# Three of eight one-hots by lane or row made on GpSimd in the sort's placement and in the build of a graph kernel

## Chip, cores and metric

The kernel runs on 1 core of one Trainium2 chip. The metric is the device time of one execution in microseconds, lower is better. TensorE is written PE in the profile (its weight load PEld), VectorE DVE, ScalarE ACT, GpSimd POOL, SyncE SP.

## What is computed

```
x: 3125 nodes x 256;  50000 edges (src, dst), both below 3125
x = x + graph_conv_3_layers(layernorm(x), src, dst)   # sums over edges, by dst
x = x + mixture_16_experts_top2(layernorm(x))
x = x + graph_attention_4_heads(layernorm(x), src, dst)
x = x + mixture_8_experts_top2(layernorm(x))
```

The edges are the same in all layers. The part that matters here stands at the very start: the edges are sorted into chunks of 128 by bucket (a window of 128 source nodes and one of four groups of 800 target nodes, 100 buckets), and from the sorted chunks a table `counts` is built, which holds for every pair of nodes how many edges join them. The convolutions then are dense products with this table.

## The kernel before

The stages of the kernel stand in blocks, one after the other; within a block each engine has its own list of instructions and they meet in semaphores. Two blocks are touched.

`place_edges` (L535 to L719) sorts. The edges lie as 125 partitions of 400 columns. After the keys, the counts of the buckets and the ranks of the edges (L594 to L646), each edge has a position: a chunk (0 to 495) and a lane in it (0 to 127). L647 to L650 split the position, and the *placement* (L651 to L659, L680 to L687, L712 to L719) moves each edge's number there by matrix products. For each of the 400 columns:

- VectorE compares the numbers 0 to 127 (`iota_h`, 16 bits) with the lane of each partition's edge, which gives a one-hot of 128 lanes, `lane_hot` (L656), and compares the numbers 0 to 495 with its chunk and multiplies by the edge's target, `chunks` (L658);
- ScalarE multiplies the lane one-hot by a power of two that carries the source, `lane_p` in bfloat16 (L686);
- TensorE multiplies the two, 128 x 125 by 125 x 496, and adds up in one bank of PSUM (L716).

Columns are handled in batches of eight, with two halves of each buffer: a half is written again when `used` says that TensorE is through with it (L653, L683). GpSimd has nothing to do in this block.

`count_edges` (L738 to L837) is the *build*. For each of the 496 chunks VectorE makes a one-hot by row within the window, `rows` (128 wide, L770), and one by number within the group, `numbers` (800 wide, L772); TensorE multiplies them in two halves of 400 columns (L800) and adds up in one of four regions of PSUM, the bucket's. ScalarE copies a finished bucket out and clears its region (L813, L814, L817), and SyncE stores it (L825). GpSimd reads, for each batch of eight chunks, from `need` how many regions must have been released before each four chunks, waits for that and grants them to TensorE (L777 to L780, L725); TensorE waits for the grant every fourth chunk (L796). `numbers` has 16 buffers, `rows` has two halves of eight.

```
dve.tensor_scalar(lane_hot[:, n % 2, r, :], k.iota_h[0:EP, 0:P], lane[:, one], None,
                  ALU.is_equal).then_inc(lane_ready, 1)                                # L656
dve.tensor_scalar(rows[:, n // batch % 2, n % batch, :], k.iota_h[:, 0:P], s.row[:, n:n + 1], None,
                  ALU.is_equal).then_inc(row_ready, 1)                                 # L770
```

Three other places are mentioned below. The experts' sort (`sort_whole`, L416 to L503) does the same for the mixtures in smaller form: VectorE makes five lane one-hots in one operation (L455) and then five by chunk (L458), while GpSimd multiplies the five of L455 by a part of the number (L471). `gat_finish` (L1962 on) has VectorE work on five pieces (L1993, L1994) beside GpSimd's subtraction of 1 from x (L1977). The setup (L236 to L250) fills constants on GpSimd.

Of the kernel before, what the change touches and what calls it, by code (L numbers as in the profile page):

```python
# [20 lines left out]
F32 = mybir.dt.float32  # L21
F16 = mybir.dt.float16
BF16 = mybir.dt.bfloat16
# [3 lines left out]
ALU = mybir.AluOpType  # L27
# [3 lines left out]
P = 128  # L31
# [5 lines left out]
EP = 125  # L37
# [497 lines left out]
def place_edges(k, s, jobs):  # L535
# [10 lines left out]
    with ctx:  # L546
        chain, hot_ready, totals, counted, based, col_ready, col_moved, past_ready, mapped, ranked, picked = (
            sem(n) for n in ("chain", "hot_ready", "totals", "counted", "based", "col_ready", "col_moved", "past_ready",
                             "mapped", "ranked", "picked"))
        lane_ready, scaled, chunk_ready, used, placed = (  # L550
            sem(n) for n in ("lane_ready", "scaled", "chunk_ready", "used", "placed"))
        batch = 8
        at = s.free

        def edges(dt=F32):
# [14 lines left out]
        col_i, col_j = wide([EM], I32)[0:BUCKETS, :], wide([EM], I32)[0:BUCKETS, :]  # L570
        col = wide([2, EM], F16)[0:BUCKETS]
        past = wide([EC])[0:BUCKETS, :]
        lane_hot, lane_p = wide([2, batch, P], F16)[0:EP], wide([2, batch, P], BF16)[0:EP]
        assert at <= E0 * 2048
        chunks = room(k, 0, [2, batch, EC], F16)[0][0:EP]
        small = sb("small", [P, 8])
# [15 lines left out]
        def _(dve):  # L592
# [54 lines left out]
            link(dve.tensor_scalar(int_b, int_a, 7, None, ALU.logical_shift_right))  # L647
            link(dve.tensor_copy(chunk, int_b))
            link(dve.tensor_scalar(int_b, int_a, 127, None, ALU.bitwise_and))
            link(dve.tensor_copy(lane, int_b))  # L650
            for n in range(batches):  # L651
                if n >= 2:
                    dve.wait_ge(used, n - 1)  # L653
                for r in range(batch):
                    one = slice(n * batch + r, n * batch + r + 1)
                    dve.tensor_scalar(lane_hot[:, n % 2, r, :], k.iota_h[0:EP, 0:P], lane[:, one], None,  # L656
                                      ALU.is_equal).then_inc(lane_ready, 1)
                    dve.tensor_scalar(chunks[:, n % 2, r, :], k.iota_h[0:EP, 0:EC], chunk[:, one], part_a[:, one],  # L658
                                      ALU.is_equal, ALU.mult).then_inc(chunk_ready, 1)  # L659
            dve.wait_ge(placed, 1)  # L660
# [18 lines left out]
        @block.scalar  # L679
        def _(act):  # L680
            for n in range(batches):
                if n >= 2:
                    act.wait_ge(used, n - 1)  # L683
                for r in range(batch):
                    act.wait_ge(lane_ready, n * batch + r + 1)
                    act.activation(lane_p[:, n % 2, r, :], lane_hot[:, n % 2, r, :], ACT.Copy,  # L686
                                   scale=power[:, n * batch + r:n * batch + r + 1].bitcast(F32)).then_inc(scaled, 1)  # L687

        @block.tensor
        def _(pe):  # L690
            for b in range(BUCKETS):
                pe.wait_ge(hot_ready, b + 1)
                last = pe.matmul(sum_t, k.column[0:EP, BUCKETS - 1 - b:2 * BUCKETS - 1 - b], s.hot[0:EP, b, :],
                                 start=(b == 0), stop=(b == BUCKETS - 1))
            last.then_inc(totals, 1)
            pe.wait_ge(counted, 1)
            pe.matmul(base_ps, k.before[B, B], count, start=True, stop=True)
            pe.matmul(ends_ps, k.upto[B, B], count, start=True, stop=True).then_inc(based, 1)
            pe.wait_ge(past_ready, 1)
            pe.matmul(owner_ps, k.ones[B, 0:1], past, start=True, stop=True)  # L700
            pe.matmul(win_ps, third, past, start=True, stop=True)
            pe.matmul(group_ps, coef[B, :], past, start=True, stop=True)
            pe.matmul(row_ps, ends, k.ident[B, B], start=True, stop=True).then_inc(mapped, 1)
            pe.wait_ge(col_moved, 32)
            for b in range(BUCKETS):
                if b >= 2:
                    pe.wait_ge(picked, b - 1)
                pe.matmul(ranks[b % 2], k.upto_x[0:EP + 2, 0:EP], s.hot[0:EP + 2, b, :], start=True,
                          stop=True).then_inc(ranked, 1)
            pe.wait_ge(picked, BUCKETS)  # L710
            pe.matmul(slot, k.zero_h[:, 0:P], k.iota_h[:, 0:EC], start=True, stop=False, skip_group_check=True)
            for n in range(EM):  # L712
                h, r = n // batch % 2, n % batch
                pe.wait_ge(chunk_ready, n + 1)
                pe.wait_ge(scaled, n + 1)
                last = pe.matmul(slot, lane_p[:, h, r, :], chunks[:, h, r, :], start=False, stop=False, skip_group_check=True)  # L716
                if r == batch - 1:
                    last.then_inc(used, 1)
            pe.matmul(slot, k.zero_h[:, 0:P], k.iota_h[:, 0:EC], start=False, stop=True, skip_group_check=True).then_inc(placed, 1)  # L719
# [18 lines left out]
def count_edges(k, s, counts):  # L738
# [7 lines left out]
    nc, ps = k.nc, k.ps  # L746
    ctx, sem, sb = phase(k, "counts")
    with ctx:
        row_ready, number_ready, built, full, copied, staged, evacuated, granted = (
            sem(n) for n in ("row_ready", "number_ready", "built", "full", "copied", "staged", "evacuated", "granted"))  # L750
        STAGES = 4
        stored = [sem(f"stored{j}") for j in range(STAGES)]
        batch, W = 8, GROUP + 4
        numbers, at = room(k, 0, [2 * batch, W], F16)
        rows, at = room(k, at, [2, batch, P], F16)
        stage, at = room(k, at, [STAGES, GROUP], U16)
        assert at <= E0 * 2048
        table = counts.rearrange("(p w) d -> p w d", w=TILES)
# [5 lines left out]
        @block.vector  # L764
        def _(dve):
            dve.memset(numbers[:, :, GROUP:GROUP + 1], 1.0).then_inc(number_ready, 1)
            for n in range(EC):
                if n >= 2 * batch and n % batch == 0:
                    dve.wait_ge(built, n - batch)
                dve.tensor_scalar(rows[:, n // batch % 2, n % batch, :], k.iota_h[:, 0:P], s.row[:, n:n + 1], None,  # L770
                                  ALU.is_equal).then_inc(row_ready, 1)
                dve.tensor_scalar(numbers[:, n % (2 * batch), 0:GROUP], k.iota_h[:, 0:GROUP], s.number[:, n:n + 1], None,  # L772
                                  ALU.is_equal).then_inc(number_ready, 1)

        @block.gpsimd
        def _(pool):
            for b in range(batches):  # L777
                for need in chunk_values(k, pool, s.need, 2 * b, 2, 1, BUCKETS):
                    pool.wait_ge(evacuated, need)
                    pool.sem_inc(granted, 1)  # L780

        @block.tensor
        def _(pe):
# [5 lines left out]
            for n in range(EC):  # L789
                if n % batch == 0:  # L790
                    here = at
                    if n + batch < EC:
                        at = region_offsets(k, pe, s.bank, n + batch, batch)
                pe.wait_ge(row_ready, n + 1)
                pe.wait_ge(number_ready, n + 2)
                if n % 4 == 0:  # L796
                    pe.wait_ge(granted, n // 4 + 1)
                for j in range(2):
                    width = HALF + j
                    last = pe.matmul(flat[:, bass.ds(here[n % batch] + j * 512, width)], rows[:, n // batch % 2, n % batch, :],  # L800
                                     numbers[:, n % (2 * batch), j * HALF:j * HALF + width], start=False, stop=False,
                                     skip_group_check=True)
                last.then_inc(built, 1)
# [1296 lines left out]
```

## Time and profile before

| | us |
|---|---|
| median of 3 runs | 2975.31 |
| lowest, highest | 2972.49, 2977.40 |
| profiled execution, time | 2974.32 |
| profiled execution, span | 2972.6 |

| engine | busy us | share of the span |
|---|---|---|
| TensorE matmul | 2301.2 | 77% |
| TensorE weight load | 1762.9 | 59% |
| VectorE | 1746.1 | 59% |
| ScalarE | 795.2 | 27% |
| GpSimd | 840.3 | 28% |

The span is the time from the first to the last instruction of one execution that the hardware profiler recorded. The busy time of an engine is the time in which it had at least one instruction under way; its instructions overlap somewhat, so the mean duration of a kind can be longer than the distance from one start to the next. Idle time is put down to the instruction that ended it. Register, branch and semaphore instructions do not count as busy.

### The profile page before, as it was taken

The page shows a single profiled execution, that of the slowest core. Times are in us where ns is not written, and L with a number is a line of the kernel's source. Part 1 is how long each engine was busy: PE and PEld are TensorE (multiplying, and loading weights), DVE is VectorE, ACT ScalarE, POOL GpSimd, SP SyncE. Part 2 cuts the span into 40 slices and gives each one's busy share as a digit, 9 for nine tenths or more (in the row PEclk, how much of TensorE's full clock was granted, in tenths as well). Part 3 has the DMA queues.
Part 4 walks back from the last instruction along what each step waited for, and adds up shares of the span by engine and source line. Part 5 has one row for each costly group of instructions (what it writes and reads, how often), then busy time and mean ns, then how long its engine had stood idle before and what let it go on. Part 6 is the DMA issues. An engine that isn't in the chain of part 4 may idle for free. (4 is left out here: it accounts for less than half of the span.)

```text
span 2972.6 us, 51662 instructions
## 1 busy us (share of the span) xinstructions
PE 2301.2 (77%) x14159; PEld 1762.9 (59%) x14160; DVE 1746.1 (59%) x5311; ACT 795.2 (27%) x2253; POOL 840.3 (28%) x851
## 2 busy tenths in 40 slices
PE   6777888669999999994499943688788777239994
PEld 3211333358887887884499812566566665228982
DVE  7999999853332322225633356577777765763334
ACT  0388677331111110002333321111111110233331
POOL 0000000030001000000322270777777773223216
PEclk7699999899999999995699956788988877559995
DMA  3000122234332434316222220411111146002224
GB/s 72 1 1 1 65 93 95 73 100 120 111 110 87 122 86 120 100 45 219 87 71 71 58 83 13 142 29 29 29 29 29 29 26 17 32 15 73 68 60 131
DMA packets 203709, 203.91 MB, mean 69 GB/s; under 512 B 46680, under 2 KB 178604, under 8 KB 203564
## 3 DMA queue, kind: packets, MB, share of 16 engines
q1 hardware_dynamic: 171660, 138.93, 15.3%
q0 software_dynamic: 31904, 63.15, 11.0%
q8 instruction: 79, 1.29, 0.2%
q14 instruction: 66, 0.54, 0.1%
HBM read 139.86 MB, written 61.63 MB: 68 GB/s over the span
## 5 line engine op out<-in xcount | busy, mean ns | idle before, releaser
L1047 PE MATMUL ps<-big 128*128 128x256 bf16 (+1 forms) x5625 | 636.1, 274 | 18.6 <-DMA big<-convs_held 18.6
L1047 PEld LDWEIGHTS ps<-big 128*128 128x128 f16 x5625 | 550.8, 98 | 93.1 <-DMA big<-convs_held 19.5
L1852 POOL DMA_INDIRECT gat_sum_msg<-gat_table,gat_sum_idx x496 | 473.9, 955 | 229.2 <-issue 148.5
L1886 PE MATMUL ps<-big,gat_sum_hot 128*128 128x260 f32 x992 | 320.0, 476 | 127.7 <-DVE big L1942 127.4
L1886 PEld LDWEIGHTS ps<-big,gat_sum_hot 128*128 128x128 f32 x992 | 215.0, 234 | 208.7 <-DVE big L1942 174.6
L1942 DVE TENSOR_TENSOR big<-big,ps 128x260 f32 x496 | 210.8, 425 | 72.3 <-issue 37.9
L800 PE MATMUL ps<-big 128*128 128x400 f16 x992 | 210.4, 338 | 35.9 <-DVE big L770 23.0
L1602 PEld LDWEIGHTS ps<-moe_experts_x_t,moe_experts_w 128*128 128x128 f32 x1920 | 226.7, 194 | 4.8 <-issue 1.8
L1602 PE MATMUL ps<-moe_experts_x_t,moe_experts_w 128*128 128x128 f32 x1920 | 227.3, 277 | 1.0 <-DVE moe_experts_x_t L1555 1.0
L1613 PE MATMUL ps<-big,moe_experts_hid_t 128*128 x960 | 217.8, 380 | 3.9 <-ACT moe_experts_hid_t L1538 3.9
L1538 ACT ACTIVATE moe_experts_hid_t<-ps,moe_b_t 128x128 f32<-128x128 f32 x480 | 137.2, 370 | 272.4 <-PE ps L1602 272.3
L1517 POOL DMA_INDIRECT moe_experts_rows<-xn_table,moe_experts_idx x120 | 129.2, 1077 | 284.6 <-ACT moe_experts_idx L1543 246.9
L772 DVE TENSOR_SCALAR big<-iota_h,slots_number 128x800 f16<-128x800 f16 x496 | 206.2, 416 | 0.0
L686 ACT ACTIVATE big<-big 125x128 bf16<-125x128 f16 x400 | 160.6, 402 | 138.7 <-DVE big L656 106.8
L1613 PEld LDWEIGHTS ps<-big,moe_experts_hid_t 128*128 128x128 f32 x960 | 177.7, 190 | 27.2 <-issue 5.5
L800 PEld LDWEIGHTS ps<-big 128*128 128x128 f16 x992 | 95.1, 96 | 151.4 <-issue 105.5
L993 POOL DMA_DIRECT2D pieces<-big x75 | 59.7, 961 | 442.2 <-DVE big L1126 423.4
L716 PE MATMUL ps<-big 125*128 125x496 f16 x400 | 149.0, 375 | 45.9 <-ACT big L686 10.7
L1559 DVE COPY moe_experts_w<-big 128x1024 f32 x124 | 86.1, 694 | 156.9 <-PE ps L1602 152.0
L1820 ACT COPY big<-ps 128x512 f32<-128x512 f32 x124 | 68.2, 588 | 408.1 <-PE ps L1869 408.0
L1878 PEld LDWEIGHTS ps<-big 128*128 128x128 f32 x992 | 147.1, 230 | 34.7 <-issue 31.9
L1178 DVE SCALAR_TENSOR_TENSOR convs_v<-ps,deg_in,conv_b 128x256 f32<-128x256 f32 x75 | 36.3, 484 | 219.5 <-PE ps L1047 218.2
(341 smaller groups left out, 3177.6 us busy)
## 6 DMA issues: line engine op xcount, KB each, us to landing
big<-counts SPq DMA_DIRECT2D x120, 480.0 KB, 4.8
counts<-big SPq DMA_DIRECT2D x100, 200.0 KB, 1.9
big<-in_L_ffn_w SPq DMA_DIRECT2D x8, 2048.0 KB, 14.8
y_table<-moe_experts_y SPq DMA_DIRECT2D x120, 128.0 KB, 2.0
pieces<-big POOLq DMA_DIRECT2D x75, 192.0 KB, 2.6
big<-in_L_ffn_W SPq DMA_DIRECT2D x4, 2048.0 KB, 19.2
gat_sum_msg<-gat_table,gat_sum_idx POOLq DMA_INDIRECT x496, 2.4
xn_table<-moe_gate_xn SPq DMA_DIRECT2D x50, 128.0 KB, 1.7
```

Of the source, the lines that this page charges most:

```text
L686: act.activation(lane_p[:, n % 2, r, :], lane_hot[:, n % 2, r, :], ACT.Copy, scale=power[:, n * batch + r:n * batch + r + 1].bitcast(F32)) ...
L716: last = pe.matmul(slot, lane_p[:, h, r, :], chunks[:, h, r, :], start=False, stop=False, skip_group_check=True)
L772: dve.tensor_scalar(numbers[:, n % (2 * batch), 0:GROUP], k.iota_h[:, 0:GROUP], s.number[:, n:n + 1], None, ALU.is_equal).then_inc(number_ ...
L800: last = pe.matmul(flat[:, bass.ds(here[n % batch] + j * 512, width)], rows[:, n // batch % 2, n % batch, :], numbers[:, n % (2 * batch), ...
L1047: last = pe.matmul(sums[u % 2][:, 0:width], adj[:, jj % 2, w, i * P:(i + 1) * P], part[:, n % 2, q, w, 0:width], start=(w == 0 and q == 0) ...
L1538: last = act.activation(hid_t[:, r % 2, f * P:(f + 1) * P], ps[:, 4 + r % 2, f * P:(f + 1) * P], func, bias=moe.b1_t[:, bass.ds(mine[r], 1 ...
L1602: last = pe.matmul(ps[:, 4 + r % 2, f * P:(f + 1) * P], w1[:, r % 2, h * FF + f * P:h * FF + (f + 1) * P], x_t[:, r % 2, h * P:(h + 1) * P ...
L1613: last = pe.matmul(ps[:, 6 + r % 2, 0:D], hid_t[:, r % 2, f * P:(f + 1) * P], w2[:, :, f * D:(f + 1) * D], start=(f == 0), stop=(f == KF - 1))
L1852: pool.indirect_dma_start(out=msg[:, g, c, :], out_offset=None, in_=table[:, :], in_offset=bass.IndirectOffsetOnAxis(ap=idx[:, g, c:c + 1] ...
L1878: last = pe.matmul(left[:, c * HEADS:(c + 1) * HEADS], hot_t[:, g % 2, c, :], rows[:, bass.ds(windows[c], 1), HD + HEADS:GW], start=True, ...
L1886: pe.matmul(sums[c], hot[:, g, c, :], val[:, g % 2, c, :], start=True, stop=True).then_inc(summed, 1)
L1942: dve.tensor_tensor(here, here, sums[c], ALU.add).then_inc(added, 1)
```

## The change

In the placement, of each batch of eight columns VectorE makes the lane one-hots of the first five (`own = 5`), ScalarE scales those five, and GpSimd makes the scaled one-hot of the last three in one operation each, straight into `lane_p`. In the build VectorE makes the row one-hots of the first five chunks of a batch and GpSimd those of the last three, in a buffer of its own with four batches (`ROWS = 4`), two batches ahead of its grants. Chunk and number one-hots stay on VectorE, all eight. TensorE's products are the same. A new semaphore, `located`, tells GpSimd that the lanes are there.

```
 # place_edges
-        lane_hot, lane_p = wide([2, batch, P], F16)[0:EP], wide([2, batch, P], BF16)[0:EP]
+        lane_hot, lane_p = wide([2, own, P], F16)[0:EP], wide([2, batch, P], BF16)[0:EP]
-            link(dve.tensor_copy(lane, int_b))
+            dve.tensor_copy(lane, int_b).then_inc(located, 1)
+            dve.wait_ge(located, 1)
...
+                    if r < own:
+                        dve.tensor_scalar(lane_hot[:, n % 2, r, :], k.iota_h[0:EP, 0:P], lane[:, one], None,
+                                          ALU.is_equal).then_inc(lane_ready, 1)
...
-                for r in range(batch):
-                    act.wait_ge(lane_ready, n * batch + r + 1)
+                for r in range(own):
+                    act.wait_ge(lane_ready, n * own + r + 1)
...
+        @block.gpsimd
+        def _(pool):
+            pool.wait_ge(located, 1)
+            for n in range(batches):
+                if n >= 2:
+                    pool.wait_ge(used, n - 1)
+                for r in range(own, batch):
+                    one = slice(n * batch + r, n * batch + r + 1)
+                    pool.tensor_scalar(lane_p[:, n % 2, r, :], k.iota_h[0:EP, 0:P], lane[:, one], power[:, one].bitcast(F32),
+                                       ALU.is_equal, ALU.mult).then_inc(pooled, 1)
...
-                pe.wait_ge(scaled, n + 1)
+                if r < own:
+                    pe.wait_ge(scaled, n // batch * own + r + 1)
+                else:
+                    pe.wait_ge(pooled, n // batch * (batch - own) + r - own + 1)
 # count_edges
-        rows, at = room(k, at, [2, batch, P], F16)
+        rows, at = room(k, at, [2, own, P], F16)
+        pool_rows, at = room(k, at, [ROWS, batch - own, P], F16)
...
+                if n % batch < own:
+                    dve.tensor_scalar(rows[:, n // batch % 2, n % batch, :], k.iota_h[:, 0:P], s.row[:, n:n + 1], None,
+                                      ALU.is_equal).then_inc(row_ready, 1)
...
+            def make_rows(b):
+                if b >= ROWS:
+                    pool.wait_ge(built, (b - ROWS + 1) * batch)
+                for r in range(own, batch):
+                    n = b * batch + r
+                    pool.tensor_scalar(pool_rows[:, b % ROWS, r - own, :], k.iota_h[:, 0:P], s.row[:, n:n + 1], None,
+                                       ALU.is_equal).then_inc(pooled, 1)
+
+            make_rows(0)
+            make_rows(1)
             for b in range(batches):
                 for need in chunk_values(k, pool, s.need, 2 * b, 2, 1, BUCKETS):
                     pool.wait_ge(evacuated, need)
                     pool.sem_inc(granted, 1)
+                if b + 2 < batches:
+                    make_rows(b + 2)
...
-                pe.wait_ge(row_ready, n + 1)
+                b, r = n // batch, n % batch
+                if r < own:
+                    pe.wait_ge(row_ready, b * own + r + 1)
+                    row = rows[:, b % 2, r, :]
+                else:
+                    pe.wait_ge(pooled, b * (batch - own) + r - own + 1)
+                    row = pool_rows[:, b % ROWS, r - own, :]
```

## Rows read from the trace of the kernel before

**Rows 1.** Busy us of PE, PEld, DVE, ACT, POOL, clock, by stretch
```profile
40.00:70.00 30.00, 23.29 (x43) 7.09 (x41) 22.10 (x42) 0.00 (x0) 0.00 (x0) 0.50 0.04 3
...
114.19:306.82 192.63, 148.44 (x399) 38.23 (x399) 192.63 (x800) 160.45 (x400) 0.00 (x0) 0.98 0.00 1
...
312.00:560.14 248.14, 212.25 (x998) 95.87 (x998) 248.14 (x993) 166.68 (x297) 0.00 (x0) 0.99 0.23 82
```

**Rows 2.** Groups by line in the placement: busy us, mean ns | idle before
```profile
L658 DVE TENSOR_SCALAR big<-iota_h,big 125x496 f16<-125x496 f16 x400 | 158.1, 395 | 0.0
...
L656 DVE TENSOR_SCALAR big<-iota_h,big 125x128 f16<-125x128 f16 x400 | 96.3, 241 | 0.0
...
L686 ACT ACTIVATE big<-big 125x128 bf16<-125x128 f16 x400 | 160.6, 402 | 138.7 <-DVE big L656 106.8
...
L716 PE MATMUL ps<-big 125*128 125x496 f16 x398 | 148.3, 375 | 45.7 <-ACT big L686 10.7
```

**Rows 3.** The same view in the build
```profile
L772 DVE TENSOR_SCALAR big<-iota_h,slots_number 128x800 f16<-128x800 f16 x496 | 206.2, 416 | 0.0
...
L770 DVE TENSOR_SCALAR big<-iota_h,slots_row 128x128 f16<-128x128 f16 x496 | 120.0, 242 | 0.6 <-PEq L546 0.6
...
L800 PE MATMUL ps<-big 128*128 128x400 f16 x496 | 169.0, 341 | 35.9 <-DVE big L770 23.0 <-DVE big L772 11.8
...
L817 ACT CAST ps<-zero_h 128x802 f32<-128x802 f16 x99 | 82.3, 832 | 8.8 <-ACT row_sums L814 0.4
...
L813 ACT CAST big<-ps 128x800 uint16<-128x800 f32 x100 | 82.3, 823 | 78.4 <-SPq L832 77.7
```

**Rows 4.** Timeline of VectorE in the placement: start us, duration us
```profile
140.20 0.24 DVE L656 TENSOR_SCALAR big<-iota_h,big 125x128 f16<-125x128 f16 x1
140.36 0.40 DVE L658 TENSOR_SCALAR big<-iota_h,big 125x496 f16<-125x496 f16 x1
140.68 0.24 DVE L656 TENSOR_SCALAR big<-iota_h,big 125x128 f16<-125x128 f16 x1
```

**Rows 5.** Timeline of VectorE in the build
```profile
360.01 0.25 DVE L770 TENSOR_SCALAR big<-iota_h,slots_row 128x128 f16<-128x128 f16 x1
360.17 0.43 DVE L772 TENSOR_SCALAR big<-iota_h,slots_number 128x800 f16<-128x800 f16 x1
360.51 0.25 DVE L770 TENSOR_SCALAR big<-iota_h,slots_row 128x128 f16<-128x128 f16 x1
```

**Rows 6.** L458 by itself (ns min/median/max), and the sort's timeline
```profile
L458 DVE TENSOR_SCALAR moe_sort_chunks<-iota_h,moe_chunk x100: 224/228/1296, 1425.5 to 2668.5; 128x64 f16<-128x64 f16 x50, 128x56 f16<-128x56 f16 x50
...
1428.07 0.38 DVE L458 TENSOR_SCALAR moe_sort_chunks<-iota_h,moe_chunk 128x64 f16<-128x64 f16 x2
...
1428.21 1.40 DVE L458 TENSOR_SCALAR moe_sort_chunks<-iota_h,moe_chunk 128x64 f16<-128x64 f16 x2
...
1428.32 1.26 POOL L471 TENSOR_TENSOR moe_sort_both<-moe_sort_lane_hot,moe_part_b 128x640 f16<-128x640 f16 x1 [1.23 <-DVE moe_sort_lane_hot L455]
```

**Rows 7.** Three lines of the later graph stage by themselves (ns min/median/max)
```profile
L1977 POOL TENSOR_SCALAR x_sb<-x_sb x5: 3472/4217/4412, 2526.6 to 2542.8; 128x1280 f32<-128x1280 f32 x5
...
L1993 DVE TENSOR_TENSOR big<-big,gat_finish_inv x5: 1485/1494/4275, 2529.6 to 2552.3; 128x1280 f32<-128x1280 f32 x5
...
L1994 DVE TENSOR_TENSOR big<-big,gat_finish_b x5: 1491/1494/4162, 2531.2 to 2553.8; 128x1280 f32<-128x1280 f32 x5
```

**Rows 8.** Timeline of GpSimd in the setup
```profile
1.09 0.29 POOL L237 TENSOR_SCALAR_AFFINE_SELECT ident<-ones 128x128 f32<-128x128 f32 x1
...
2.62 0.25 POOL L246 IOTA iota<- 128x128 f32 x1
...
2.94 0.55 POOL L247 IOTA iota_f<- 128x496 f32 x1
```

**Rows 9.** L725 by itself, on GpSimd's queue in the build
```profile
L725 POOLq TENSOR_LOAD <-slots_need x62: 507/514/794, 311.9 to 539.2; - x62
...
L725 POOLq FUSED_REGOPS  x124: 147/147/195, 312.6 to 540.0; - x124
```

More of the change, by code:

```diff
@@ L549, in place_edges @@
                              "mapped", "ranked", "picked"))
-        lane_ready, scaled, chunk_ready, used, placed = (
-            sem(n) for n in ("lane_ready", "scaled", "chunk_ready", "used", "placed"))
-        batch = 8
+        located, lane_ready, scaled, pooled, chunk_ready, used, placed = (
+            sem(n) for n in ("located", "lane_ready", "scaled", "pooled", "chunk_ready", "used", "placed"))
+        batch, own = 8, 5
         at = s.free
@@ L655, in _ @@
                     one = slice(n * batch + r, n * batch + r + 1)
-                    dve.tensor_scalar(lane_hot[:, n % 2, r, :], k.iota_h[0:EP, 0:P], lane[:, one], None,
-                                      ALU.is_equal).then_inc(lane_ready, 1)
+                    if r < own:
+                        dve.tensor_scalar(lane_hot[:, n % 2, r, :], k.iota_h[0:EP, 0:P], lane[:, one], None,
+                                          ALU.is_equal).then_inc(lane_ready, 1)
                     dve.tensor_scalar(chunks[:, n % 2, r, :], k.iota_h[0:EP, 0:EC], chunk[:, one], part_a[:, one],
@@ L748, in count_edges @@
     with ctx:
-        row_ready, number_ready, built, full, copied, staged, evacuated, granted = (
-            sem(n) for n in ("row_ready", "number_ready", "built", "full", "copied", "staged", "evacuated", "granted"))
-        STAGES = 4
+        row_ready, pooled, number_ready, built, full, copied, staged, evacuated, granted = (
+            sem(n) for n in ("row_ready", "pooled", "number_ready", "built", "full", "copied", "staged", "evacuated", "granted"))
+        STAGES, ROWS, own = 4, 4, 5
         stored = [sem(f"stored{j}") for j in range(STAGES)]
@@ L769, in _ @@
                     dve.wait_ge(built, n - batch)
-                dve.tensor_scalar(rows[:, n // batch % 2, n % batch, :], k.iota_h[:, 0:P], s.row[:, n:n + 1], None,
-                                  ALU.is_equal).then_inc(row_ready, 1)
+                if n % batch < own:
+                    dve.tensor_scalar(rows[:, n // batch % 2, n % batch, :], k.iota_h[:, 0:P], s.row[:, n:n + 1], None,
+                                      ALU.is_equal).then_inc(row_ready, 1)
                 dve.tensor_scalar(numbers[:, n % (2 * batch), 0:GROUP], k.iota_h[:, 0:GROUP], s.number[:, n:n + 1], None,
@@ L799, in _ @@
                     width = HALF + j
-                    last = pe.matmul(flat[:, bass.ds(here[n % batch] + j * 512, width)], rows[:, n // batch % 2, n % batch, :],
+                    last = pe.matmul(flat[:, bass.ds(here[r] + j * 512, width)], row,
                                      numbers[:, n % (2 * batch), j * HALF:j * HALF + width], start=False, stop=False,
```

## The prediction

> **What bounds the kernel now.** The spans came first: the kernel's stages are separate blocks, so each of the two changed stretches lengthens or shortens the kernel by its own length, if nothing later in it is the bound. The row of busy time by stretch [rows 1] is then the one to read: the placement's loop lasts 192.6 us and the build's 248.1 us, and in both VectorE is busy for the whole stretch (192.63 of 192.63, 248.14 of 248.14), while TensorE is at 148 and 212, ScalarE at 160 and 167, and GpSimd at 0. The groups by line say the same from the side of idle time: the VectorE lines L656, L658, L770 and L772 have 0.0 to 0.6 us of idle time before them [rows 2, 3]; TensorE and ScalarE are the ones that wait for them (35.9 us of TensorE's in the build). So VectorE's pace is the length of both loops, 441 of 2973 us.
>
> That pace is not the mean duration, since VectorE's instructions overlap: L656 shows 241 ns and L658 395 ns, but they start 0.16 and 0.32 us apart [rows 4]. 192.63 us over 400 edge columns is 0.482 us a pair. In the build a pair starts every 0.50 us, 0.16 for the row one-hot and 0.34 for the number [rows 5], and 248.14 over 496 chunks is 0.500. The operation to be moved costs VectorE 0.16 us each time, not 0.24.
>
> **What the change removes.** Three of eight L656 leave VectorE, 50 batches x 3 = 150, and three of eight L770, 62 x 3 = 186. Together 336 x 0.16 = 53.8 us: 24.0 in the placement, 29.8 in the build. ScalarE also loses 150 of its 400 L686, 0.40 us each [rows 2], which is worth nothing, as it has 32 us free in that stretch. Were this all, a batch would cost VectorE 3.37 instead of 3.85 us in the placement and 3.52 instead of 4.00 in the build, with TensorE next at 212 us of busy time in the build [rows 1] against a loop of 218. TensorE would then be close to it, but behind it.
>
> **What it adds.** 336 GpSimd TENSOR_SCALARs of 128 16-bit elements, with one or two scalars read per partition. GpSimd was empty, so their own time is not on the path. Does VectorE still run at its pace beside them? The trace has the answer for the same form of VectorE instruction, in the experts' sort. L458 is a TENSOR_SCALAR that compares iota_h with a scalar per partition, 16 bits in and out, as L656 and L770 are. It has a median of 228 ns and a maximum of 1296 [rows 6]. Two of them in a row take 0.38 us from the first start to the last end, so their starts are 0.15 apart. The two that begin at 1428.21 take 1.40 us, and beside the second of them, from 1428.32, stands a GpSimd operation of 1.26 us (L471) [rows 6]. Thus 1.40 - 0.38 = 1.02 us of VectorE's time went to an operation of 1.26 us: 0.24 less than its duration, or 0.81 of it. That this is no single case is seen from the maximum, 1296 ns, 1.07 over the median. In a later stage another pair shows it with other operations: the VectorE L1993 and L1994 of 1280 elements take 1.49 us each when nothing runs beside them, and 4.16 to 4.28 beside L1977, a GpSimd TENSOR_SCALAR [rows 7]; 2.67 to 2.79 us more each, and L1977's too go from 3.47 to 4.2. They alternate. So a GpSimd operation holds VectorE up for most of its own duration, and costs nothing only if it is very short.
>
> How long is one of 128 elements? No row shows it. From below: the select of 128 elements took 0.29 us, the iota 0.25 [rows 8]. By size: iotas of 128 and 496 elements differ by 0.30 us, so 0.15 us is fixed; L1977 at its shortest is 3.47 us for 1280, 2.7 ns an element [rows 7], so 0.35 for 128, and 0.15 + 0.35 = 0.50 us. From above: that L471's 1.26 us hardly depends on its 640 elements, or that two scalars per partition cost as much as its second input. I take 0.50, since L1977 is the one row of the same operation. What VectorE loses is then 0.50 - 0.24 = 0.26 us by the constant reading of L458, or 0.81 x 0.50 = 0.40 by the proportional one. I take the middle, 0.33 us for each.
>
> The sum, for each moved one-hot: -0.16 + 0.33 = +0.17 us. Placement 150 x 0.17 = +25.5, build 186 x 0.17 = +31.6, together +57 us. The profiled execution took 2974.3 us around its span of 2972.6; 2974.3 + 57 = 3031, and as it lies 1 us below the median of the runs shown, I predict 3032 us (+1.9%).
>
> Bounds. If the operation is as short as the select, 0.29 us, and VectorE loses 0.29 - 0.24 = 0.05, the sum is 336 x (0.05 - 0.16) = -37 us: 2938. If nothing is lost, -54: 2921. If it takes 1.26 and costs 1.02, it is 336 x 0.86 = +289: 3264. Halfway between 0.29 and 1.26 is 0.78, which costs 0.54 to 0.63, say 0.59, and so 336 x 0.43 = +144: 3119.
>
> Two rules of the Trainium skill bear on these two numbers, one each way. Its page "SBUF — State Buffer", section "Who interferes with whom", says that VectorE in its two-port modes and GpSimd take one shared pair of ports in turn, the loser being blocked for the whole of the other's instruction. By that the loss would be the full estimated 0.50 us, and the sum 336 x 0.34 = +114; the sort's row shows 1.02 of 1.26 and is what I use. Its page "GPSIMD Engine Reference", section "4.1 Engine selection", has GpSimd at roughly line rate for one-input operations; that would make ours, as an estimate, 0.15 us fixed and 0.11 of work, below the select, and the change a gain. L1977 with its 2.7 ns an element disagrees, so that rule has only the chance that I give the short operation below.
>
> **What is late next.** In the placement GpSimd waits for `used` as the others do and can work a batch ahead (two halves of lane_p). Three operations at 0.50, each waiting for up to one VectorE operation (0.32), are 2.5 us of a batch that now takes about 3.85 + 0.51 = 4.4; it isn't late. Nothing is queued behind its waits there. In the build its grants for TensorE are queued behind the rows of the batch after next: a batch now has three operations (2.5 us) and the load of two numbers, 0.51 and twice 0.15 us [rows 9], 3.3 of 4.5 us. Its rows have four buffers and run two batches ahead, so TensorE finds them done. A grant can be late by the three operations when the release of a region by ScalarE (L817 and L813, 0.83 + 0.82 us a bucket [rows 3]) came late already; TensorE then stands for a microsecond, and VectorE, which may be up to 16 numbers ahead, goes on. I put that at nothing; without this cover it would be 62 x 0.5 = 31 us at most.
>
> **The rivals.**
> *GpSimd's operations don't slow VectorE.* For: the four lines' instructions are short, with 0.16 us starts, and ours reads one tensor where L471 reads two. Against: L1977 also reads one, and blocks. -54: about 2921.
> *They do, but are short* (up to 0.37 us, loss below 0.14): between -37 and -6, 2938 to 2969. For: the select at 0.29 [rows 8]. Against: L1977's rate.
> *Within 0.2%*: loss of 0.14 to 0.18 us.
> *GpSimd is slow and becomes the bound.* From about 1.1 us each, three make over 3.3 us and, with the waits for VectorE and the load, over 4.5 a batch; VectorE stands 0.9 us for each by then: 336 x 0.74 = +250, about 3225. For: no row of 128 elements with scalars per partition. Against: nothing in 128 elements asks for it.
> *TensorE's clock falls.* It is granted 1.00 in nearly all of both loops and 0.50 in the stretch of ranks ahead of them [rows 1], where TensorE also waits at each step. If the build's slower pace brought it to 1.2 GHz, a chunk's 801 columns would need 0.67 us against 0.54 forecast, 496 x 0.13 = +64 on top: about 3096. Against: TensorE's share falls only from 85% (212 of 248) to about 76% (212 of 280).
>
> **How the numbers follow.** Forecast (loss 0.18 to 0.7 us, slower by 6 to 180) 0.62; no contention 0.10; short operation 0.11; within 0.2% 0.04; GpSimd the bound 0.08; clock 0.05. 0.2%, or 6 us, is about what a measurement of this kernel can tell from no change. Faster 0.21, same 0.04, slower 0.75. The range from 2935 to 3140 leaves out the case without contention and costs above 0.8 us.
>
> **What would show it.** In the changed kernel's groups, the GpSimd TENSOR_SCALARs have a mean near 0.5 us (longer where they wait); the mean of VectorE's lines rises above 241/395 and 242/416 ns, with a maximum near 0.7, at three instructions in each batch; the placement's loop lasts 218 us and the build's 280, with VectorE still without idle time. I am wrong if VectorE's durations don't change (then the loops are 169 and 218), if GpSimd's spans are near 0.3 or near 1 us, or if VectorE shows idle time before L656 or L770, as then GpSimd or TensorE sets the pace.

## The result and the profile after

The changed kernel takes 2960.17 us (median of 5 runs, 2959.35 to 2962.87) against 2975.31 before; the ratio is 0.9953 with a 95% interval of 0.9938 to 0.9967. So it is 15 us faster, where 57 us slower was forecast. The profiled execution took 2962.64 us, its span is 2960.9.

The busy time by stretch for the two loops, to be read against [rows 1] (length, then busy us of PE, PEld, DVE, ACT, POOL, the granted clock):

```profile
114.88:296.00 181.12, 138.38 (x399) 38.33 (x399) 181.12 (x650) 98.57 (x250) 155.00 (x150) 0.98 0.00 1
300.93:546.47 245.54, 197.78 (x997) 97.03 (x997) 238.66 (x807) 165.77 (x297) 222.61 (x186) 0.97 0.23 83
```

The placement's loop went from 192.6 to 181.1 us, the build's from 248.1 to 245.5. In the placement VectorE is still busy throughout. In the build it is not: 238.66 of 245.54. GpSimd is busy for 155.00 and 222.61 us, not for the 75 and 93 that 0.50 us an operation would give.

The groups by line of the changed kernel, over both loops, to be read against [rows 2, 3] (busy us, mean ns | idle time before, and what ended it). L658 and L660 are the old L656 and L658, L788 and L790 the old L770 and L772, L836 the old L800; L699 and L800 are GpSimd's new operations:

```profile
L800 POOL TENSOR_SCALAR big<-iota_h,slots_row 128x128 f16<-128x128 f16 x186 | 222.6, 1214 | 20.2 <-ACT ps L853 9.8 <-POOLq L546 8.4 <-PE ps L836 2.0
L790 DVE TENSOR_SCALAR big<-iota_h,slots_number 128x800 f16<-128x800 f16 x496 | 200.5, 434 | 0.0
L836 PE MATMUL ps<-big 128*128 128x400 f16 x496 | 171.4, 346 | 47.8 <-DVE big L788 16.1 <-DVE big L790 15.1 <-POOL big L800 14.5
...
L660 DVE TENSOR_SCALAR big<-iota_h,big 125x496 f16<-125x496 f16 x400 | 155.9, 419 | 0.0
L699 POOL TENSOR_SCALAR big<-iota_h,big 125x128 bf16<-125x128 f16 x150 | 155.0, 1042 | 132.6 <-DVE big L650 110.1 <-PE ps L732 22.5
...
L788 DVE TENSOR_SCALAR big<-iota_h,slots_row 128x128 f16<-128x128 f16 x310 | 91.6, 296 | 7.5 <-PE ps L836 6.9 <-PEq L546 0.6
...
L658 DVE TENSOR_SCALAR big<-iota_h,big 125x128 f16<-125x128 f16 x250 | 69.3, 277 | 0.0
```

Four readings. VectorE's lines are longer than before, 277 for 241 and 419 for 395 ns in the placement, 296 for 242 and 434 for 416 in the build, so GpSimd does disturb it. But it is a matter of some 20 to 50 ns on each, and no instruction stretches as L458 did: L788's maximum is 386 ns, L790's 526. GpSimd's operations take 1.04 and 1.21 us. And in the build there are two new kinds of waiting: TensorE waits 14.5 us for GpSimd's rows, and VectorE, before L788, 6.9 us for TensorE to set numbers free. The two lines by themselves (ns min/median/max):

```profile
L800 POOL TENSOR_SCALAR big<-iota_h,slots_row x186: 593/828/2667, 300.9 to 534.5; 128x128 f16<-128x128 f16 x186
...
L788 DVE TENSOR_SCALAR big<-iota_h,slots_row x310: 234/305/386, 300.9 to 544.9; 128x128 f16<-128x128 f16 x155
```

And how one of the long GpSimd operations looks beside VectorE, in the timeline of the changed build:

```profile
401.95 0.24 DVE L788 TENSOR_SCALAR big<-iota_h,slots_row 128x128 f16<-128x128 f16 x1
402.11 0.42 DVE L790 TENSOR_SCALAR big<-iota_h,slots_number 128x800 f16<-128x800 f16 x1
402.45 0.30 DVE L788 TENSOR_SCALAR big<-iota_h,slots_row 128x128 f16<-128x128 f16 x1
402.67 0.42 DVE L790 TENSOR_SCALAR big<-iota_h,slots_number 128x800 f16<-128x800 f16 x1
...
403.25 2.18 POOL L800 TENSOR_SCALAR big<-iota_h,slots_row 128x128 f16<-128x128 f16 x1
...
403.17 1.43 DVE L790 TENSOR_SCALAR big<-iota_h,slots_number 128x800 f16<-128x800 f16 x4
...
404.52 0.39 DVE L788 TENSOR_SCALAR big<-iota_h,slots_row 128x128 f16<-128x128 f16 x1
404.83 0.42 DVE L790 TENSOR_SCALAR big<-iota_h,slots_number 128x800 f16<-128x800 f16 x1
```

From 402.45 to 402.67 are 0.22 us where the pace is 0.16: VectorE lost 0.06 us. While GpSimd's operation from 403.25 takes 2.18 us, VectorE makes four numbers at its full pace (1.43 us from the first start to the last end, and 3 x 0.34 + 0.42 = 1.44). There it is GpSimd that waits. Only after them, from 404.52 to 404.83, are there 0.31 us where the pace is 0.16: VectorE loses 0.15 us within this operation of 2.18.

The sum by the loops: the placement had 24.3 us to gain (150 x 0.162, the distance of the starts) and gained 11.5, so it lost 12.8, or 0.085 for each operation. The build had 30.1 (186 x 0.162) and gained 2.6: 6.9 are VectorE's idle time, and 20.6 are left, 0.11 for each of 186. The two loops give 14.1 us of the 15.1.

### The profile page after: what moved, and what is told of

It reads as the page before. It is cut to its first block and busy times, and to the rows that moved or that the text cites. A ratio compares the mean times of both kernels' runs of the same rounds, so it can differ in the third digit from the quotient of the medians.

```text
span 2960.9 us, 51512 instructions
## 1 busy us (share of the span) xinstructions
PE 2291.1 (77%) x14159; PEld 1778.2 (60%) x14160; DVE 1725.5 (58%) x4975; ACT 732.3 (25%) x2103; POOL 1216.4 (41%) x1187
## 5 line engine op out<-in xcount | busy, mean ns | idle before, releaser
L1922 PEld LDWEIGHTS ps<-big,gat_sum_hot 128*128 128x128 f32 x992 | 219.0, 237 | 196.3 <-DVE big L1978 160.2
L836 PE MATMUL ps<-big 128*128 128x400 f16 x992 | 196.0, 343 | 47.8 <-DVE big L788 16.1
L800 POOL TENSOR_SCALAR big<-iota_h,slots_row 128x128 f16<-128x128 f16 x186 | 222.6, 1214 | 20.2 <-ACT ps L853 9.8
L699 POOL TENSOR_SCALAR big<-iota_h,big 125x128 bf16<-125x128 f16 x150 | 155.0, 1042 | 132.6 <-DVE big L650 110.1
L790 DVE TENSOR_SCALAR big<-iota_h,slots_number 128x800 f16<-128x800 f16 x496 | 200.5, 434 | 0.0
L836 PEld LDWEIGHTS ps<-big 128*128 128x128 f16 x992 | 96.4, 97 | 147.6 <-issue 90.9
L732 PE MATMUL ps<-big 125*128 125x496 f16 x400 | 138.8, 381 | 44.4 <-ACT big L688 26.1
## 6 DMA issues: line engine op xcount, KB each, us to landing
big<-in_L_ffn_w SPq DMA_DIRECT2D x8, 2048.0 KB, 14.5
```

Of the source, the lines that this page charges most:

```text
L699: pool.tensor_scalar(lane_p[:, n % 2, r, :], k.iota_h[0:EP, 0:P], lane[:, one], power[:, one].bitcast(F32), ALU.is_equal, ALU.mult).then_i ...
L800: pool.tensor_scalar(pool_rows[:, b % ROWS, r - own, :], k.iota_h[:, 0:P], s.row[:, n:n + 1], None, ALU.is_equal).then_inc(pooled, 1)
L836: last = pe.matmul(flat[:, bass.ds(here[r] + j * 512, width)], row, numbers[:, n % (2 * batch), j * HALF:j * HALF + width], start=False, s ...
L1922: pe.matmul(sums[c], hot[:, g, c, :], val[:, g % 2, c, :], start=True, stop=True).then_inc(summed, 1)
```

## Experiments

**1. Each half alone.** `place_only` has the changed `place_edges` and the `count_edges` of before, `build_only` the other way round.

> The changed placement with the build of before. The trace of the changed kernel has VectorE's placement loop at 181.1 us against 192.7 before, and the build's at 245.5 against 248.1. Theory 1 (the two halves are independent, and nearly all of the gain is the placement's): this kernel is 10 to 13 us faster than before, near 2964 us. Rival (the later start of the build, the layout of the buffers or the later stages give the gain): clearly less than 10 us, with the rest in the other half.

> The changed build with the placement of before. Theory 1: the build's loop is again 245 to 246 us, so 2 to 4 us faster than before, near 2972 us, where 186 x 0.16 = 29.8 us had left VectorE. Rival (the build only did badly because the placement ahead of it had changed): 10 us faster or more.

Measured: `place_only` 2965.15 us against 2976.37 of before (ratio 0.9964, 0.9950 to 0.9978), loops 181.3 and 248.1. `build_only` 2975.17 (ratio 0.9996, 0.9986 to 1.0005), loops 192.7 and 245.2, with 6.9 us of idle VectorE again. As theory 1 had it, the halves are independent and nearly all of the gain is the placement's 11 us. The build's loop is 2.9 us shorter, as expected, but the whole kernel by only about 1 where 2 to 4 were expected, and that can't be told from nothing.

**2. What an operation costs VectorE, by itself.** In `x128_ptr` GpSimd does what it does in the changed kernel, at the same points, but into spare buffers, and the other engines keep all their work:

```
+                for r in range(5, 8):
...
+                    pool.tensor_scalar(spare[:, r - 5, :], k.iota_h[0:EP, 0:P], lane[:, one], power[:, one].bitcast(F32),
+                                       ALU.is_equal, ALU.mult).then_inc(padded, 1)
...
+                for r in range(5, 8):
...
+                    pool.tensor_scalar(spare[:, r - 5, :], k.iota_h[:, 0:P], s.row[:, n:n + 1], None, ALU.is_equal).then_inc(padded, 1)
```

> The kernel before, with GpSimd's 336 operations added as they are in the changed kernel, but with results that nobody reads: VectorE, ScalarE and TensorE keep all their work. So what the two loops grow by is what the operations cost VectorE and nothing else. Theory 1 (an operation of 128 elements holds VectorE up for about 0.1 us, however long its own record is): placement 192.7 + 150 x 0.09 = about 206 us, build 248.1 + 186 x 0.12 = about 270 us, if VectorE's waits for the build's buffers stay away. Theory 2 (the prediction's, the loss is a large share of the operation's duration, which is 0.8 to 1.2 us in the changed kernel): 0.33 us or more each, placement 242 us or more, build 309 or more.

The loops by stretch, as above:

```profile
115.06:316.51 201.45, 152.88 (x399) 38.50 (x399) 201.45 (x800) 160.39 (x400) 146.50 (x150) 0.94 0.00 1
321.63:587.63 266.00, 206.23 (x998) 96.84 (x998) 264.47 (x993) 166.78 (x297) 246.13 (x186) 0.98 0.21 77
```

Placement 201.45 - 192.63 = 8.8 us for 150 operations, 0.059 each; build 264.47 (without 1.5 us of idle VectorE) - 248.14 = 16.3 for 186, 0.088 each. Theory 2, the prediction's, falls: it needed 0.33. Theory 1 had the size, a little too high (0.09 and 0.12, loops of 206 and 270). Both numbers come from one profiled execution.

**3. How long GpSimd's operation is alone.** `solo` puts 36 unread operations beside the ranks.

> The kernel before with 36 unread GpSimd operations put beside the ranks (between 40 and 112 us), where VectorE copies from PSUM under a mask and TensorE waits for it: six each of 128 elements with a constant, with one scalar per partition, with two; 640 elements with a constant; 640 with two inputs; 496 in 32 bits. Theory 1 (in the changed kernel GpSimd waits for VectorE during most of its 0.8 to 2.6 us, as VectorE's 16-bit compares keep it out): alone, 128 elements take 0.4 to 0.6 us whatever the scalars are, and the loss of the ranks is near nothing. Rival (reading scalars per partition is slow in itself): the forms with scalars take 0.8 to 1.0 us alone too, the one with a constant 0.5.

The timeline of GpSimd there (start us, us from the first start to the last end, count at the end of the line); each row comes from a window of its own:

```profile
47.61 3.50 POOL L702 TENSOR_SCALAR big<-iota_h,iota_f 125x128 f16<-125x128 f16 x6
...
51.10 3.13 POOL L702 TENSOR_SCALAR big<-iota_h,iota_f 125x128 f16<-125x128 f16 x4
...
55.86 11.25 POOL L702 TENSOR_SCALAR big<-iota_h 125x640 f16<-125x640 f16 x6
...
67.19 7.31 POOL L702 TENSOR_TENSOR big<-iota_h 125x640 f16<-125x640 f16 x6
```

The same operations by themselves (ns min/median/max):

```profile
L702 POOL TENSOR_SCALAR big<-iota_h x12: 527/1326/1812, 43.5 to 65.3; 125x128 f16<-125x128 f16 x6, 125x640 f16<-125x640 f16 x6
L702 POOL TENSOR_SCALAR big<-iota_h,iota_f x12: 597/695/797, 47.6 to 55.0; 125x128 f16<-125x128 f16 x12
L702 POOL TENSOR_TENSOR big<-iota_h x6: 1254/1254/1256, 67.2 to 73.3; 125x640 f16<-125x640 f16 x6
```

By their own durations: 128 elements take 0.60 us with one scalar per partition and 0.79 with two (they start 0.58 and 0.78 apart, by the count); with a constant the shortest of six took 0.53, but their mean was 0.60. 640 elements take 1.81 with a constant and 1.25 with two inputs. The second scalar thus costs 0.19 us, and the first at most 0.07. So theory 1 ("whatever the scalars are") is right up to one of them, and for two the rival's 0.8 is nearly met. In the changed build the operation that takes 0.60 alone takes 1.21 on average, in the placement 0.79 became 1.04. The kernel's time of 2970.92 us (one run) shows no loss from operations beside the ranks, and its two loops are 192.7 and 248.2.

**4. Size and form.** All are variants of `x128_ptr` with other operations in each loop; their spare buffers, which nobody reads, are made to fit:

```
x128_imm   placement: (iota[0:128], 5.0, 2.0, is_equal, mult)      build: (iota[0:128], 5.0, None, is_equal)
x128_swap  the two exchanged
x128_one   placement: one scalar per partition                     build: two
x256       both: (iota[0:256], 5.0, None, is_equal)
x640       placement: tensor_tensor 640, one a batch               build: (iota[0:640], 5.0, None, is_equal), one a batch
x128_pair  as x128_ptr, for r in range(6, 8)
```

> The same as x128_ptr, but the added GpSimd operations compare with constants in the instruction instead of scalars read per partition. Theory 1a (the reading of the scalars is a part of what VectorE loses and most of what GpSimd waits for): GpSimd's records fall clearly below 0.8 us, VectorE's loss per operation below that of x128_ptr. Theory 1b (only the streaming of the 128 elements counts): VectorE's loss is the same as in x128_ptr, about 0.1 us, and GpSimd's records stay at 0.8 to 1.2 us.

> The kernel before with one GpSimd operation of 640 16-bit elements added per batch, unread: in the placement a TENSOR_TENSOR of two inputs (50 of them, the form of the sort's L471), in the build a TENSOR_SCALAR of one input with a constant (62). Theory 1 (VectorE stands while the operation's elements stream; a fixed part of each GpSimd operation, some 0.4 us or more, costs VectorE nothing): about 1.0 us each in the placement, so 192.7 + 50 = 243 us, and in the build 640 x 0.83 = 0.5 us for one input (the loss in x128 was 0.09), so 248 + 33 = 281 us. Theory 2 (as in x128, VectorE never waits more than about 0.14 us for one GpSimd operation or hold, and the sort's row was peculiar to its loop): both under 0.3 us each, loops below 208 and 267 us.

> As x128_imm, with the two forms of the operation exchanged: the one-step compare with 16-bit float output now in the placement, the compare and multiply with bfloat16 output in the build. In x128_imm VectorE lost 0.22 us per operation in the placement and 0.08 in the build. Theory a (the form decides): 0.08 in the placement, so a loop of about 205 us, and 0.22 in the build, so about 289. Theory b (what decides is which of VectorE's instructions the operation meets, and that goes with the loop): 0.2 in the placement, near 225 us, and 0.1 or less in the build, below 268.

> As x128_swap's placement form in both loops, but 256 elements wide. With a constant and one step, 128 elements cost VectorE 0.08 us in the build and 640 cost 0.87. Theory 1 (the loss grows with the elements from the first on, (0.87 - 0.08) / 512 = 1.5 ns each): 0.08 + 0.20 = 0.28 us per operation in the build, 186 of them, loop about 300 us. Rival (there is a step somewhere between 128 and 640, for instance where an operation no longer fits into what the engine can hold back): 0.1 us, loop below 270, or 0.6 and more, loop above 360 us.

> As x128_swap, but with scalars per partition: the placement's added operations compare with one scalar and write 16-bit floats, the build's have two scalars. In the placement the loss was 0.20 to 0.22 us with constants (either form) and 0.06 with two scalars. Theory a (reading a scalar per partition makes the operation wait until VectorE leaves the port, so that its elements stream where VectorE needs it least): near 0.06 again in the placement, loop below 205 us, and 0.07 to 0.09 in the build, 261 to 265. Theory b (the two scalars only made the operation longer and sparser; with one it is short and costs as the constant): 0.15 us or more in the placement, loop above 215.

> As x128_ptr, but two instead of three operations per batch of eight (100 in the placement, 124 in the build), all unread. In both6 the placement with two lost only 1.6 us in all to them (0.016 us each), in the changed kernel with three 12.8 (0.085). Theory a (the first two of a batch are nearly free and the third is not, as it meets VectorE at another point of its round): placement 192.7 + 100 x 0.02 to 0.03 = about 195 us, against 201.5 with three. Theory b (each costs the same, and both6 was a chance of its own order of one-hots): 192.7 + 100 x 0.058 = 198.5 us.

What VectorE lost, all from the loops' lengths in the same way (VectorE's idle time left out, each in one profiled execution). "Alone" is the duration in `solo`:

| kernel | placement: operation, alone | loop | loss each | build: operation | loop | loss each |
|---|---|---|---|---|---|---|
| before | none | 192.7 | | none | 248.1 | |
| x128_pair | 2 scalars, 0.79 | 194.6 | 0.019 (x100) | 1 scalar | 257.8 | 0.078 (x124) |
| x128_ptr | 2 scalars | 201.5 | 0.059 (x150) | 1 scalar | 264.5 | 0.088 (x186) |
| x128_one | 1 scalar, 0.60 | 218.2 | 0.170 | 2 scalars | 256.8 | 0.047 |
| x128_swap | constant, one step, 0.53 | 223.2 | 0.203 | constant, two steps | 261.8 | 0.073 |
| x128_imm | constant, two steps | 225.3 | 0.217 | constant, one step | 263.5 | 0.083 |
| x256 | constant, 256 elements | 257.2 | 0.430 | the same | 275.1 | 0.145 |
| x640 | two inputs, 640, 1.25 | 246.7 | 1.08 (x50) | constant, 640, 1.81 | 302.2 | 0.87 (x62) |

- `x640` confirms what [rows 6] showed. The same timeline, in the placement:

```profile
150.62 1.34 DVE L658 TENSOR_SCALAR big<-iota_h,big 125x128 f16<-125x128 f16 x1
150.65 1.25 POOL L703 TENSOR_TENSOR big<-iota_h 125x640 f16<-125x640 f16 x1 [3.69 <-PE ps L732]
```

  The sort's case was not peculiar; it just does not scale down by a fixed share or a fixed difference. Theory 1 had the placement right (1.0) and the build too small (0.5 for 0.87).
- `x128_imm`: neither theory. GpSimd's records did fall (mean 0.68 and 0.95 us), but in the placement VectorE's loss rose to 0.217. A shorter GpSimd operation cost more.
- `x128_swap`: theory b. The two forms cost 0.20 and 0.22 in the placement, 0.07 and 0.08 in the build. The loop decides. That it does so by which of VectorE's instructions the operation meets is the theory's reading; the loops differ in other things too. The durations agree with it: in `x128_imm` both of VectorE's lines grow in the placement (to 280 ns from 241 and to 441 from 395), in the build only the short one (to 293 from 242, but 419 for 416).
- `x256`: neither. From 128 to 256 elements it is 1.8 ns an element in the placement, against 1.6 over the first 128; in the build 0.5, and from 256 to 640 there 1.9.
- `x128_one`: one scalar is not enough in the placement (0.17, theory b); two make it 0.06 there and 0.05 in the build. In this build GpSimd is busy for all 264.15 us of the loop and VectorE is idle for 7.3 of them; the 256.8 in the table leaves them out.
- `x128_pair`: theory a. Two a batch lose 1.9 us in all in the placement, the third adds 6.9, or 0.14 each; in the build two lose 0.078 each, and the third adds 6.7 us, 0.11 each.

**5. How many one-hots to move.** In each kernel only `own` is changed, in the build (`build6`, `build7`) or also in the placement (`both6`, `place4_build6`).

> The changed kernel with GpSimd making two instead of three of eight row one-hots in the build (own = 6 there; the placement stays at three). Theory 1 (in the build GpSimd's queue is full: rows of 1.2 us each and the loads of the grants, so that with three TensorE and then VectorE come to stand, 6.9 us of idle VectorE in the changed kernel): that idle time goes, GpSimd's mean per row falls or stays, and the loop is 62 x (6 x 0.162 + 8 x 0.338 + 2 x 0.11) = about 241 us against 245.5, so about 4 us faster than the changed kernel, near 2956. Rival (only VectorE's count matters): 62 x 0.16 = 10 us slower in the loop than with three, less the loss of 62 x 0.11, so about 249 and the time near 2963.

> As build6, with one of eight on GpSimd in the build. Theory 1: no idle VectorE, loop 62 x (7 x 0.162 + 8 x 0.338 + 0.11) = about 244.5 us, so near the changed kernel's 2960, 1 us faster or equal; worse than build6 by 3 us. Rival (GpSimd's operations cost VectorE more than they take off as soon as there are several in a row, so that fewer is always better): faster than build6.

> Two of eight one-hots on GpSimd in the placement as well (build6 has three there and two in the build). Theory 1 (in the placement GpSimd keeps up with three, there is no idle VectorE, and a moved one-hot gains 0.162 us and loses 0.08): 50 moved one-hots fewer, so about 50 x 0.08 = 4 us slower than build6's 2952, near 2956. Rival (the loss comes mostly with the third in a row, as in the build, where going from three to two took 8 us off): faster than build6, below 2950.

> Four of eight on GpSimd in the placement, two in the build. Theory 1 (GpSimd's rate is the limit as soon as its operations no longer fit: they start 1.06 us apart in the changed kernel, so four take 4.2 us where VectorE would need 4 x 0.163 + 8 x 0.319 = 3.2 us): the placement's loop becomes 50 x 4.2 = about 212 us, VectorE shows idle time in it, and the time is about 2951.9 + 31 = 2983. Rival (GpSimd's operations get shorter when VectorE stands, towards the 0.79 us that they take alone): loop 50 x 3.3 to 3.5 = 165 to 175 us, and the time 6 to 16 us below build6.

| kernel | GpSimd's, placement / build | us | ratio to before (95%) | placement | build |
|---|---|---|---|---|---|
| changed kernel | 3 / 3 | 2960.17 | 0.9953 (0.9938 to 0.9967) | 181.1 | 245.5 |
| build7 | 3 / 1 | 2958.31 | 0.9941 (0.9924 to 0.9958) | 180.8 | 244.0 |
| build6 | 3 / 2 | 2951.91 | 0.9921 (0.9904 to 0.9937) | 181.6 | 237.2 |
| both6 | 2 / 2 | 2949.08 | 0.9912 (0.9895 to 0.9928) | 178.0 | 237.0 |
| place4_build6 | 4 / 2 | 2952.50 | 0.9923 (0.9906 to 0.9939) | 181.6 | 237.5 |

The loops of `both6`, by stretch:

```profile
115.31:293.34 178.03, 133.00 (x399) 38.28 (x399) 178.03 (x700) 120.45 (x300) 101.70 (x100) 0.98 0.00 1
298.27:535.29 237.02, 202.04 (x997) 96.01 (x997) 237.01 (x869) 165.84 (x297) 223.46 (x124) 0.99 0.24 86
```

And its groups by line:

```profile
L800 POOL TENSOR_SCALAR big<-iota_h,slots_row 128x128 f16<-128x128 f16 x124 | 223.5, 1819 | 17.7 <-POOLq L546 9.4 <-ACT ps L853 5.9 <-PE ps L836 2.3
L790 DVE TENSOR_SCALAR big<-iota_h,slots_number 128x800 f16<-128x800 f16 x496 | 197.8, 419 | 0.0
...
L660 DVE TENSOR_SCALAR big<-iota_h,big 125x496 f16<-125x496 f16 x400 | 151.5, 399 | 0.0
...
L788 DVE TENSOR_SCALAR big<-iota_h,slots_row 128x128 f16<-128x128 f16 x372 | 106.5, 286 | 0.6 <-PEq L546 0.6
...
L658 DVE TENSOR_SCALAR big<-iota_h,big 125x128 f16<-125x128 f16 x300 | 81.2, 271 | 0.0
```

Without the third row VectorE has no idle time in the build (237.01 of 237.02), as theory 1 said for `build6`, and the loss for each operation falls from 0.11 to 0.07: the loop is 237, below the 241 expected. But GpSimd's mean per row did not "fall or stay", as theory 1 had it: it rose from 1.21 to 1.81 us (1.82 in `both6`), and GpSimd is busy for 223 us of the shorter loop with two rows a batch as with three. So its busy time does not say how much room it has. With two rows a batch only VectorE's short lines are longer than before (286 for 242 and 271 for 241 ns); the long ones are at 419 for 416 and 399 for 395, where with three they were at 434 and 419. `build7` came out as expected (244.5). `both6` went the rival's way: the placement with two is 3.6 us shorter than with three, since its two lose only 1.6 us in all (0.016 each), as `x128_pair` then showed with VectorE's order unchanged. `place4_build6` disproves its theory 1: GpSimd's four fit, 0.91 us apart, with no idle VectorE, though GpSimd is now busy for 181.55 of the 181.64 us. The rival's loop of 165 to 175 is missed too, for the 200 operations cost 21.4 us (160.2 + 21.4), 0.107 each.

So `both6` has the lowest time of the kernels that ran, 26 us faster than before and 11 faster than the change. Its lead of 3 us over `build6` rests on the placement's loop, 178.0 for 181.6 us; the intervals of the two ratios overlap.

## Why the prediction was wrong

The direction was wrong: slower was forecast, and the kernel is faster. The range from 2935 to 3140 does hold the time, but only since it takes in a rival's interval. (By the prediction's own sum its upper end stands for a loss of 0.65 us, not for the 0.8 that it names.) Two of its signs of being wrong came: GpSimd's spans are near 1 us, and VectorE has idle time before L788, the old L770.

**The bound and the price of what is removed: right.** VectorE set both loops, and a one-hot that leaves it is worth 0.162 us. The changed loops are their instructions at the old distances, plus what is lost.

**The length of GpSimd's operation: somewhat low alone, and low beside VectorE.** 0.50 us was forecast, 0.60 (one scalar) and 0.79 (two) are measured alone. In the loops it is 1.21 and 1.04. The prediction did allow each operation a wait for one VectorE operation, 0.32 us, so 0.82 in all; in the build, where 0.60 became 1.21, the wait is about twice that.

**The loss of VectorE for each operation: the step that failed.** The term "0.33 us each" measured 0.085 in the placement and 0.11 in the build, and the price alone, in `x128_ptr`, was 0.059 and 0.088. With the former the same sum gives 24.3 - 12.8 = 11.5 and 30.1 - 20.6 - 6.9 = 2.6 us gained. The distance was not in the two ends of the estimate but in what they rest on: the 0.33 came from scaling one row, 1.02 us lost beside an operation of 1.26 us and 640 elements, by duration: as 0.24 less than it, or 0.81 of it. Both readings were lines through one point. The runs show shares from 2% of the duration alone (two scalars, two a batch: 0.019 of 0.79) to 86% (1.08 of 1.25). The lower bound, 0.05 us by the select's duration, was lower than the loss but for the wrong reason: the operation isn't short, but VectorE loses only a small part of its length.

**GpSimd in the build "put at nothing": wrong, and it cost 6.9 us.** The prediction allowed 3.3 of 4.5 us a batch. VectorE was faster and GpSimd slower than assumed: three operations of 1.21 us are 3.6 of the 3.96 us a batch that the loop took, and GpSimd stops besides for the grants (9.8 us before L800 for ScalarE's release of a region, L853). That it is nearly always busy is not by itself what makes its rows late, for with two a batch it is as busy. TensorE waited 14.5 us for rows, and the cover of 16 numbers ran out seven times. `build6` took the third away, and with it went TensorE's waits for rows and VectorE's idle time (237.19 us busy of 237.19).

**The rivals.** The time lies in the interval of "short operation", 2938 to 2969, which had a chance of 0.11; that is luck, for its condition was an operation of up to 0.37 us, and none was that short. "No contention" fell (VectorE lost 33 us of its 54), and so did "GpSimd is slow and becomes the bound" at its price of +250, though in the build it is partly so. The clock stayed at 0.97 and above in both loops.

Of the Trainium skill's two rules: by "SBUF — State Buffer", "Who interferes with whom", beside VectorE's two-port modes the loser is blocked for the whole of the other's instruction. For 640 elements with two inputs the runs nearly agree (1.08 of 1.25 us), for 128 elements they do not (0.02 to 0.22 of 0.53 to 0.79). The "roughly line-rate" of the Trainium skill's "GPSIMD Engine Reference", "4.1 Engine selection", is not seen here: from 128 to 640 elements with a constant, 0.53 to 1.81 us alone, it is 2.5 ns an element. The prediction's estimate by that page, 0.11 us for 128, comes to 0.9 ns.

What stays open: why two scalars per partition make the operation cheap for VectorE (0.05 to 0.06 us) where a constant costs 0.20 in the placement and 0.08 in the build, and at which moments of an operation VectorE is kept out. That the same operation costs more in one loop than in the other is shown (`x128_swap`). That the costly operations of 128 elements are those that hit VectorE's long compares too is what the durations suggest: 441 ns in `x128_imm`'s placement and 419 in the changed one, against 399 in `both6` and 395 before. No run isolates it, and there is no law for the loss.

## What to carry to other kernels

A duration is not the time for which an operation holds another engine up, and one row gives no law to scale it by: put the operation itself beside the loop, unread, and read the loop's growth. It costs one run and gives the price before any rewiring, nearly: 0.059 and 0.088 where the change then lost 0.085 and 0.11. Then move one operation a batch at a time, and look at who waits for the helper rather than at its busy time: here the third moved operation cost more than it brought in both loops, while GpSimd was busy for 155 of 181 us in one, and in the other for 223 us with two as with three.

## What the hardware showed unexpectedly

- Contention goes both ways and is unequal: in the changed build GpSimd's operation of 0.60 us grew to 1.21 on average and 2.67 at most, while VectorE lost 0.11 for each. With two a batch it grew to 1.82, and VectorE lost 0.07.
- A shorter GpSimd operation can cost VectorE more: 0.53 us long with a constant, 0.20 lost; 0.79 long with two scalars, 0.06 lost, in the same loop.
- TensorE's clock went with the pace that VectorE left it. The placement starts at 0.50 after the ranks. Before, it is at 1.00 after some 8 us (mean 0.98 in [rows 1]). In the slower placements it was at 1.2 GHz for long: a mean of 0.71 in `x128_one` and 0.60 in `x128_swap`, 0.64 in `x128_imm` (0.56 us a column), 0.61 in `x640`, and 0.50 for the whole loop in `x256` (0.64 us a column). VectorE was busy without a pause in all five, so no time is seen to be lost by it. The row of `x256`:

```profile
114.68:371.84 257.16, 212.70 (x399) 41.47 (x399) 257.15 (x800) 160.48 (x400) 128.47 (x150) 0.50 0.00 1
```
